# Ten of the 48 sparse-embedding gathers move to row-by-row loads on SP's queue, and the last pair of tiles gets its own code without one-hots for a following tile

## What was changed

Three things change.

1. The first ten sparse gathers (in order of tile and table: tiles 0 to 2 whole and the first table of tile 3) leave POOL. SP fetches their rows instead: for each of the 128 partitions it loads ten row numbers from SBUF into registers and issues ten DMAs of one 64-number row each. It does so in 16 portions of eight partitions: one as soon as the row numbers are ready, and one after each tile's `picked_ready`, behind the load of the `keys`. `turn_sparse` waits for these rows on semaphores of their own.
2. The last pair of tiles stands as straight code behind the loop on PE, ACT and DVE, and the loop has one turn less.
3. In that code, tile 15 makes and grows no one-hots for a tile 16, and `rel` and the `keys` of a tile 16 are left out.

```diff
+    FETCHED = 10
+    LANES = P // TILES
...
-            with sp.Fori(0, PAIRS - 1) as pair:
-                for half in range(2):
-                    sp.wait_ge(picked_ready, pair * 2 + (half + 1))
-                    load_keys(half, pair * 2 + (half + 2))
-            sp.wait_ge(picked_ready, TILES - 1)
-            load_keys(0, TILES)
+            taken = [sp.alloc_register(f"row_number{i}") for i in range(FETCHED)]
+            halves = sparse_table.rearrange("v (h e) -> v h e", h=2)
+
+            def fetch_rows(first, end):
+                for lane in range(first, end):
+                    sp.load(taken, idx_sparse[lane:lane + 1, :, :].rearrange("p t n -> p (t n)")[:, 0:FETCHED])
+                    for i in range(FETCHED):
+                        row = sp.snap(taken[i], min_val=0, max_val=NS * V - 1)
+                        tile, n = i // NS, i % NS
+                        sp.dma_start(sparse_rows[lane:lane + 1, tile, n * E:(n + 1) * E].rearrange("p (h e) -> p h e", h=2),
+                                     halves[bass.ds(row, 1), :, :]).then_inc(sparse_fetched[tile // 2], 16)
+
+            sp.wait_ge(sparse_idx_ready, 1)
+            fetch_rows(0, LANES)
+            for tile in range(TILES - 1):
+                sp.wait_ge(picked_ready, tile + 1)
+                if tile + 2 < TILES:
+                    load_keys(tile % 2, tile + 2)
+                fetch_rows((tile + 1) * LANES, (tile + 2) * LANES)
...
             for tile in range(TILES):
                 for n in range(NS):
+                    if tile * NS + n < FETCHED:
+                        continue
                     gather(sparse_rows[:, tile, n * E:(n + 1) * E], sparse_table, idx_sparse[:, tile, n:n + 1],
...
-                    elif g > SHARE:
+                    elif g > SHARE and not last:
                         at, to, other = (g - SHARE - 1) * PER, tile + 1, 1 - half
...
-                grow(tile + 1, 1 - half, 2 * PER, AHEAD)
+                if not last:
+                    grow(tile + 1, 1 - half, 2 * PER, AHEAD)
                 logits_of(LAST).then_inc(logits_done, 1)
...
-            with pe.Fori(1, PAIRS) as pair:
+            with pe.Fori(1, PAIRS - 1) as pair:
                 for half in range(2):
-                    body(pair * 2 + half, half, pair, False)
+                    body(pair * 2 + half, half, pair, False, False)
+            for half in range(2):
+                body(TILES - 2 + half, half, PAIRS - 1, False, half == 1)
...
             def turn_sparse(p):
-                pe.wait_ge(sparse_landed[p], 2 * 16 * NS)
+                fetched = min(max(FETCHED - 2 * NS * p, 0), 2 * NS)
+                if fetched > 0:
+                    pe.wait_ge(sparse_fetched[p], 16 * P * fetched)
+                if fetched < 2 * NS:
+                    pe.wait_ge(sparse_landed[p], 16 * (2 * NS - fetched))
...
-                    if g == 3:
+                    if g == 3 and not last:
                         act.wait_ge(keys_landed[1 - half], 32 * (pair + (1 + half)))
...
+                    elif last:
+                        first_hot, to, other, ends = 0, tile, half, [0, 0]
...
-                heat(tile + 1, 1 - half, 14, MADE)
+                if not last:
+                    heat(tile + 1, 1 - half, 14, MADE)
                 dve.wait_ge(logits_done, tile + 1)
```

More of the change, by code:

```diff
@@ L201, in build @@
         items_landed = [sem(f"items_landed{h}") for h in range(2)]
+        sparse_fetched = [sem(f"sparse_fetched{p}") for p in range(2)]
         sparse_landed = [sem(f"sparse_landed{p}") for p in range(PAIRS)]
@@ L398, in _, with body @@
             grow(0, 0, 0, AHEAD)
-            def body(tile, half, pair, first):
+            def body(tile, half, pair, first, last):
                 base = tile * GROUPS
@@ L406, in turn_group @@
                         step = g * G + j
-                        last = nc.tensor.transpose(turned[g % 2][:, j * P:(j + 1) * P],
+                        done = nc.tensor.transpose(turned[g % 2][:, j * P:(j + 1) * P],
                                                    hist[:, half, step * D:(step + 1) * D], ident[:, :])
@@ L411, in turn_group @@
                         for n in range(NB):
-                            last = nc.tensor.matmul(turned[g % 2][n * E:(n + 1) * E, P:N], fold[:, :], picked[:, n, :],
+                            done = nc.tensor.matmul(turned[g % 2][n * E:(n + 1) * E, P:N], fold[:, :], picked[:, n, :],
                                                     start=True, stop=True)
-                    last.then_inc(group_turned, 1)
+                    done.then_inc(group_turned, 1)
                 def turn_rows():
@@ L484, in body @@
                 layer2(LAST)
[L485 removed]
+                if not last:
+                    grow(tile + 1, 1 - half, 2 * PER, AHEAD)
                 logits_of(LAST).then_inc(logits_done, 1)
             for half in range(2):
[L489 to L490 removed]
+                body(half, half, 0, half == 0, False)
+            with pe.Fori(1, PAIRS - 1) as pair:
                 for half in range(2):
[L492 removed]
+                    body(pair * 2 + half, half, pair, False, False)
+            for half in range(2):
+                body(TILES - 2 + half, half, PAIRS - 1, False, half == 1)
             def turn_sparse(p):
[L495 removed]
+                fetched = min(max(FETCHED - 2 * NS * p, 0), 2 * NS)
[3 more added lines that the diff above has]
+                    pe.wait_ge(sparse_landed[p], 16 * (2 * NS - fetched))
                 for h in range(2):
@@ L674, in _ @@
             for half in range(2):
-                body(half, half, 0, half == 0)
-            with act.Fori(1, PAIRS) as pair:
+                body(half, half, 0, half == 0, False)
+            with act.Fori(1, PAIRS - 1) as pair:
                 for half in range(2):
-                    body(pair * 2 + half, half, pair, False)
+                    body(pair * 2 + half, half, pair, False, False)
+            for half in range(2):
+                body(TILES - 2 + half, half, PAIRS - 1, False, half == 1)
             weigh(TILES - 1)
@@ L929, in body @@
                         pick()
-                        dve.wait_ge(rel_ready, tile + 2)
+                        if not last:
+                            dve.wait_ge(rel_ready, tile + 2)
                     heat(to, other, first_hot, ends[0])
@@ L950, in _ @@
             for half in range(2):
-                body(half, half, 0, half == 0)
-            with dve.Fori(1, PAIRS) as pair:
+                body(half, half, 0, half == 0, False)
+            with dve.Fori(1, PAIRS - 1) as pair:
                 for half in range(2):
-                    body(pair * 2 + half, half, pair, False)
+                    body(pair * 2 + half, half, pair, False, False)
+            for half in range(2):
+                body(TILES - 2 + half, half, PAIRS - 1, False, half == 1)
             def prelu1(p):
```

## The computation

```python
other_info = concatenate([dense_inputs] + [emb_sparse[i][sparse_inputs[:, i]] for i in range(3)])   # 3 x 64
seq_embed  = concatenate([emb_seq[i][seq_inputs[:, :, i]] for i in range(2)])                       # 40 x 128
item_embed = concatenate([emb_seq[i][item_inputs[:, i]] for i in range(2)])                         # 128
info = concatenate([q, seq_embed, q - seq_embed, q * seq_embed])          # q is item_embed, broadcast
h = sigmoid(sigmoid(info @ att_W1 + att_b1) @ att_W2 + att_b2)
att = softmax(where(mask, h @ att_Wf + att_bf, NEG_INF))
user_info = einsum('bl,bld->bd', att, seq_embed)
x = batchnorm(concatenate([user_info, item_embed, other_info]))
x = prelu(prelu(x @ ffn_W1 + ffn_b1) @ ffn_W2 + ffn_b2)
return sigmoid(x @ out_W + out_b)
```

## Where the time went without the edit

| what | value |
|---|---|
| median of 3 runs | 1620.52 us (1619.61 to 1621.79) |
| the profiled execution, its own time | 1620.25 us |
| its span in the trace | 1618.2 us |
| PE busy | 1417.5 us (88%) |
| POOL busy | 1208.9 us (75%) |
| DVE busy | 857.1 us (53%) |
| ACT busy | 398.8 us (25%) |
| mean busy share of the 16 DMA engines, 67 to 1538 us | 0.17 |

### One profiled run, no edit

One profiled execution on the slowest core, in us unless ns is written; L12 is line 12 of the kernel. 1 busy time (PEld: TensorE's weight loads), 2 busy tenths in 40 slices (PEclk: granted clock), 3 DMA queues, 4 the chain that ended last, 5 costly groups with the idle time before them and its releaser, 6 DMA issues.

```text
span 1618.2 us, 22576 instructions
## 1 busy us (share of the span) xinstructions
PE 1417.5 (88%) x7680; PEld 783.9 (48%) x7680; DVE 857.1 (53%) x2118; ACT 398.8 (25%) x726; POOL 1208.9 (75%) x1269
## 2 busy tenths in 40 slices
PE   0599999988989888988898889898988988988878
PEld 0355555554545444555554545454554544544432
DVE  5644647463544646364474636546463653746363
ACT  3422213122212212221221212122121221212123
POOL 7877777777777777777777777777777777777773
PEclk9999999999999999999999999999999999999985
DMA  8411121211112121111212112121211212121121
GB/s 165 104 27 46 27 46 28 46 28 37 37 28 46 28 46 28 27 46 28 48 27 47 27 27 47 27 47 27 47 28 27 46 27 48 27 46 28 26 28 14
DMA packets 59523, 64.11 MB, mean 40 GB/s; under 512 B 33477, under 2 KB 33811, under 8 KB 59407
## 3 DMA queue, kind: packets, MB, share of 16 engines
q0 software_dynamic: 40448, 41.50, 14.9%
q1 hardware_dynamic: 16898, 12.98, 2.9%
q10 hardware_dynamic: 2062, 8.08, 1.8%
HBM read 62.36 MB, written 0.11 MB: 39 GB/s over the span
## 4 chain that ended last, share of the span: by engine, by line
POOL 71%; issue 23%; PE 3%; DVE 1%; ACT 1%; POOLq 0%; DMA 0%; DVEq 0%
POOL hist L330 69%; POOL items L330 2%; PE grown L394 1%; DVE sums L865 1%; PE pre L505 0%; PE pre L517 0%; PE pre L506 0%; ACT pool L607 0%; PE turned L498 0%; PE turned L499 0%; PE pre L426 0%; PE pre L424 0%; DMA hist<-in_L_rec_emb_seq_dram,idx 0%; PE mid L433 0%; PE mid L440 0%
## 5 line engine op out<-in xcount | busy, mean ns | idle before, releaser
L330 POOL DMA_INDIRECT hist<-in_L_rec_emb_seq_dram,idx x1184 | 1132.0, 956 | 360.8 <-issue 360.8
L394 PE MATMUL grown<-pool,split 128*128 128x384 bf16 x4782 | 863.9, 331 | 41.1 <-DVE pool L768 41.1
L394 PEld LDWEIGHTS grown<-pool,split 128*128 128x128 bf16 x4782 | 461.6, 99 | 453.5 <-issue 157.5
L768 DVE TENSOR_SCALAR pool<-rel 128x768 bf16<-128x768 bf16 x800 | 389.6, 540 | 0.0
L892 DVE TENSOR_TENSOR prod_t<-turned,item_t 128x512 f32<-128x512 f32 x160 | 109.5, 687 | 396.9 <-ACT hist_t L632 396.1
L637 ACT ACTIVATE hidden<-pre 80x512 f32<-80x512 f32 x160 | 94.8, 592 | 620.0 <-DVE pre L900 620.0
L900 DVE TENSOR_TENSOR pre<-pre,item_part 80x512 f32<-80x512 f32 x160 | 110.9, 693 | 171.4 <-PE pre L426 171.3
L407 PE MATMUL turned<-ident,hist 128*128 128x128 f32 x592 | 99.2, 288 | 83.3 <-DMA hist<-in_L_rec_emb_seq_dram,idx 82.7
L424 PE MATMUL pre<-hist_t,w_hist 128*80 128x512 f32 x320 | 164.0, 594 | 0.0
L426 PE MATMUL pre<-prod_t,w_raw 128*80 128x512 f32 x320 | 163.5, 593 | 0.0
L865 DVE SCALAR_TENSOR_TENSOR sums<-hist,weight,sums 128x128 f32<-128x128 f32 x608 | 159.7, 345 | 0.0
(11 more groups left out here) (110 smaller groups left out, 466.6 us busy)
## 6 DMA issues: line engine op xcount, KB each, us to landing
hist<-in_L_rec_emb_seq_dram,idx POOLq DMA_INDIRECT x1184, 2.4
keys<-key_rows SPq DMA_DIRECT2D x30, 384.0 KB, 4.6
hist<-in_L_rec_emb_seq_dram ACTq DMA_DIRECT2D x6, 672.0 KB
keys<-key_rows ACTq DMA_DIRECT2D x4, 384.0 KB, 7.3
hist<-in_L_rec_emb_seq_dram ACTq DMA_DIRECT2D x2, 728.0 KB
sparse_rows<-in_L_rec_emb_sparse_dram,idx_sparse POOLq DMA_INDIRECT x48, 3.4
raw<-in_r_seq_inputs_dram SPq DMA_DIRECT2D x1, 600.0 KB, 8.5
hist<-in_L_rec_emb_seq_dram ACTq DMA_DIRECT2D x6, 90.0 KB
```

Source lines behind the costliest of these rows:

```text
L330: gp.indirect_dma_start(rows, None, table, bass.IndirectOffsetOnAxis(ap=index, axis=0)).then_inc(landed, 16)
L394: last = nc.tensor.matmul(grown[n][:, 0:MC], split[n][:, c, k, :], hot[:, slot, n * MC:(n + 1) * MC], start=(c == 0 and k == 0), stop=(c = ...
L768: last = nc.vector.tensor_scalar(hot[:, slot, :], rel[half][:, :, 0:RC], float(c), None, ALU.is_equal)
```

## Timing with the edit

The changed kernel takes **1607.73 us** (median of 4 runs, 1606.88 to 1609.21); the kernel before, run beside it, 1620.07 us. The profiled execution took 1607.81 us, its span is 1606.0 us.

A forecast was written before the change was run, and what follows sets the result against it. POOL's history gathers were taken as the bound, then PE's one-hots for tile 16 in the tail; 1620.25 - 12.2 = 1608.05, 1608.3 against the median, stated as 1608.2 us, all other costs 0; 8-in-10 range 1606.8 to 1611.5.

The forecast's parts named there:

- The bound and the forecast's mechanism: POOL's history gathers set the pace; behind them, dropping 78 one-hot matmuls, 12.7 us, moves the logits if ten gathers leave POOL.
- The logits at 1550.46: DVE's last logits in tile 15 start at 1550.46 instead of 1562.65, 12.2 us earlier.
- The clock, taken as 0: PE's clock before the last logits: loss 0 to 3.0 us, 0 taken; rival of an early fall, 1609 to 1615.5, 8%.
- What follows moves as a block: Everything behind the last logits moves 12.2 us earlier, with the same work in the same order.
- POOL's spare time in the last pair: With ten gathers fewer, POOL's last rows land by 1590.1, 4.4 us before PE asks for pair 7's at 1594.5.
- A row of SP: Each row SP fetches costs it 0.3 to 2.1 us, 0.84 taken; cost on the path 0.
- Rows beside the gathers: SP's row traffic costs POOL's gathers 0; rival that it slows them, 14 ns on each eating the gain, 6%.
- SP cannot keep up: Rival: above 1.14 us a row PE waits for SP at the first sparse transpose; above 1.15 slower than before; 5%.
- Straight code at 0: The last pair as straight code adds instructions to fetch, not to execute: 0, with a microsecond either way.

The follow-up runs named there:

- e1: The changed kernel with no row fetched by SP: all 48 sparse gathers stay on POOL, the last pair has no one-hots for tile 16; 1615.73 us, ratio 0.9964.
- e2: The kernel before with only the ten gathers' rows fetched by SP; loops, one-hots and `keys` as before; 1621.28 us, ratio 1.0003.
- e6: The kernel before with only the last pair of tiles as straight code, one-hots kept and nothing fetched by SP; 1620.24 us, ratio 0.9995.
- e3: The changed kernel with five gathers fetched by SP instead of ten; 1609.02 us, ratio 0.993.
- e4: The changed kernel with twenty gathers fetched by SP instead of ten; 1609.33 us, ratio 0.9935.
- e8: The changed kernel, ten gathers fetched, with the same spare PE matmuls as e7; 1600.22 us, ratio 0.9872.
- e9: e7 with spare matmuls only ahead of and in the first two feed-forward pairs, none in the steady ones; 1607.36 us, ratio 0.99.
- e7: The changed kernel with twenty gathers fetched and spare bf16 matmuls on PE ahead of and between the feed-forward pairs; 1599.6 us, ratio 0.9871.
- e10: e7 with two and two spare matmuls in each steady pair instead of four and four; 1601.35 us, ratio 0.9892.
- e5: The changed kernel with 24 gathers fetched by SP instead of ten; 1681.06 us, ratio 1.0371.

## Looking back

### Why the prediction was right

- **The bound and the forecast's mechanism.** e1 and the changed kernel go from gather to logits 11.5 to 12.0 us quicker than before, e2 and e6 don't: the removed one-hots set the logits, as said. That gathers must leave POOL for the gain (five are enough, in e3), and that this gives nothing by itself, is e1, e2 and e3.
- **The logits at 1550.46** came at 1550.53, by three errors that cancel. PE got to `layer1(8)` at 1540.63 instead of 1541.36 (-0.73), 0.57 of it POOL's earlier start in this execution. The walk through ACT from there to the last logits took 8.85 us (to 1549.48) where I had 8.56 (+0.29). Of this 0.11 is PE's own work up to 1545.20 (4.57 us where I had 4.46), and 0.18 is ACT: I had let its copy begin 0.10 before the sigmoid of group 9 ends, as the next two overlap in the earlier trace rows, and it began 0.08 behind it:

```profile
1546.13 0.59 ACT L662 ACTIVATE hidden<-pre 80x512 f32<-80x512 f32 x1 [1.84 <-DVE pre L927]
...
1546.80 0.48 ACT L695 COPY hist<-turned 128x384 f32<-128x384 f32 x1
```

  The third is the clock.
- **The clock, taken as 0.** The last four logits took 1.01 us here against 0.50 in the earlier trace rows, so PE was at 0.50 by 1549.5: +0.5, inside my bounds of 0 to 3.0 and not at the value I took. The row that I took it from did not carry over: the stretch from 1545 was busier (3.48 of 5 us, against 3.26 in the earlier trace rows) and was granted 0.91. It is a coin's toss; that the forecast came out so near the time is in part luck. In e4 the same row is at full clock:

```profile
1550.25 0.61 PE L458 MATMUL mid<-wf,pool 128*128 128x2 f32 x4 [0.57 <-ACT pool L667]
```

  This is the step of 12.44 against 12.86 in the table: e1, e4, e8 and e9 kept the clock, the changed kernel, e3, e7 and e10 did not. PE stood still twice just before, 0.94 and 0.57 us, in e4 as in the changed kernel.
- **What follows moves as a block.** Logits to end: 55.55 before, 55.47 after.
- **POOL's spare time in the last pair** was 1594.45 - (1584.39 + 3.4) = 6.7 us, not 4.4: the landing counts from a gather's start, as e1 shows (PE goes on 3.4 to 3.6 us behind it, three times), I had taken the slowest landing, and POOL was 0.9 earlier than I had said.
- **A row of SP** costs (43.01 + 1.22) / 80 = 0.55 us, in the bounds of 0.3 to 2.1 and below the 0.84 taken. The load of ten registers, the part without a row, took 1.22, and the rest of a row 0.42. The page "Runtime: NRT & Kernel Launch" of the Trainium skill (Instruction fetch mechanics) puts a register at some 200 ns and has in view the loads that the runtime adds to a program; for this load from SBUF the trace differs, 0.12 for each of ten, and for the next ones far less (below).
- **Rows beside the gathers.** The mean of a history gather was 957 ns without rows (e1) and 956 with ten (here and in e2). The Trainium skill's rule by which the rows, each cut in two, would all run on two of the sixteen engines ("DMA: Bandwidth & Descriptors", Why a DMA increments its semaphore by 16 and not by 1) may hold; no run shows which engines they took, and no price of it shows here.
- **SP cannot keep up** was a real rival. Its threshold of 1.14 us for each of ten rows is 11.4 us a lane, and it lies between the two runs: e4, at 81.45 / 8 = 10.2 us a lane, fits and gains nothing, e5, at 12.07, does not fit and is slower by 60 us. At ten rows it is far off.
- **Straight code at 0** is e6.

### What to carry to other kernels

Work that the last turn of a loop does for a turn that never comes can lie on the path that sets the end, even where another engine bounds the whole loop; but look at what arrives next before counting it as gained, since here over half of it would have gone to the tail of POOL's queue. Work moved to an idle queue was free here as long as each portion fitted its period, and past that the excess added up with every portion (20 rows a lane fitted, 24 did not), so price the period, not the total. And where a tail is set by PE at half clock, spare matmuls that fill its gaps may pay: here 1607.7 became 1600.2 (1599.6 with twenty gathers fetched), better than both kernels. But measure the spread: with less filler single runs took up to 1618.4.

### What the runs showed of the hardware

A load of registers from SBUF on SP grows by less than their number; line 321 in e3_fetch5 (five registers) and e4_fetch20 (twenty):

```profile
L321 SPq TENSOR_LOAD <-idx_sparse x128: 688/786/956, 87.9 to 1465.0; - x128
```

```profile
L321 SPq TENSOR_LOAD <-idx_sparse x128: 1362/1484/1659, 86.4 to 1516.0; - x128
```

With 1.22 for ten and 1.71 for 24, the second five cost 0.09 us each, the next ten 0.03, the last four 0.06. A one-row DMA addressed by a register costs SP 0.22 us for the DMA and 0.42 with what stands around it.

A PE that the profile shows busy for 4.90 of 5 us, with small float32 matmuls, stayed at 1.2 GHz to the end of the changed kernel (0.50 from 1550 on). The same matmuls with bf16 matmuls between them ran at 2.4 GHz, and in one execution (e9) went on at 2.4 GHz with no filler, busy 4.04 of 5.

POOL is not equally quick in every execution of the same instructions. One gather near 62 us, while the tables are loaded, took 4.0 us in the changed kernel and 5.7 in e1_onehots_only (timelines of POOL, in this order):

```profile
63.49 4.01 POOL L346 DMA_INDIRECT hist<-in_L_rec_emb_seq_dram,idx  x1 [0.30 <-issue]
```

```profile
61.94 5.70 POOL L331 DMA_INDIRECT hist<-in_L_rec_emb_seq_dram,idx  x1 [0.30 <-issue]
```

In e9_warm_early it took 5.71, and the later ones were slower too; on the page:

```profile
L346 POOL DMA_INDIRECT hist<-in_L_rec_emb_seq_dram,idx x1184 | 1136.5, 960 | 361.2 <-issue 361.2
```

That is 5.1 us more than the 1131.4 of the changed kernel, some 40% of this change's gain. The instructions do not cause it, nor do the rows on SP's queue: e7, with the same twenty gathers fetched, took 1131.6. e9 ran on another chip than e7, but e10, on the chip of e9, took 1133.5. What made POOL slower in e9 no run shows.
